# Graph network on one core: self loops on GpSimd by group, projections inside the next sums, ScalarE's order turned, and the load of x split over two phases

**Trace summary.** How to read it: one execution, slowest core, us unless ns; L and a number is a source line. 1 busy time by engine, 2 the same in 40 slices (tenths; PEclk the granted TensorE clock), 3 DMA queues, 4 the chain that set the end, 5 groups by cost and what they waited for, 6 DMA issues and landing times. The chain is left out here.

```text
span 2462.2 us, 36746 instructions
## 1 busy us (share of the span) xinstructions
PE 2051.5 (83%) x9303; PEld 1146.0 (47%) x9304; DVE 1577.9 (64%) x3858; ACT 1209.9 (49%) x1924; POOL 821.4 (33%) x851
## 2 busy tenths in 40 slices
PE   2777779989999999299999999996872787787787
PEld 1333335545555555177777677775551222222223
DVE  5999922321211123377777777776368999999996
ACT  1489802212212222255545454543455777787786
POOL 2777700002202112377777777775000000000000
PEclk9999779989999999599999999998985998898897
DMA  3500010000000010133333333334000000000000
GB/s 128 157 1 1 1 28 2 5 2 1 5 2 1 6 19 18 51 100 105 101 102 102 100 102 104 99 103 83 2 5 1 1 1 9 9 1 9 9 1 20
DMA packets 130493, 98.42 MB, mean 40 GB/s; under 512 B 77115, under 2 KB 115598, under 8 KB 130098
## 3 DMA queue, kind: packets, MB, share of 16 engines
q0 software_dynamic: 22848, 70.61, 10.3%
q1 hardware_dynamic: 103942, 22.74, 5.1%
q10 hardware_dynamic: 3564, 3.40, 0.4%
HBM read 89.41 MB, written 20.03 MB: 44 GB/s over the span
## 5 line engine op out<-in xcount | busy, mean ns | idle before, releaser
L975 PE MATMUL cv_py<-counts,part 125*128 125x500 fp8e4 (+1 forms) x2800 | 540.6, 356 | 12.8 <-DVE counts L1183 12.1
L1335 POOL DMA_INDIRECT gm_hs<-table,gm_slot x416 | 459.3, 1104 | 182.7 <-issue 100.8
L1880 PE MATMUL at_pn<-at_w,heads 125*65 125x500 f32 (+1 forms) x700 | 355.0, 620 | 95.8 <-DVE at_w L2121 95.5
L975 PEld LDWEIGHTS cv_py<-counts,part 125*128 125x128 f16 x2800 | 258.4, 98 | 290.2 <-DVE part L1220 12.5
L1367 PE MATMUL gm_pg<-gm_W,gm_hid 128*128 128x256 f32 x1664 | 389.2, 387 | 0.0
L1367 PEld LDWEIGHTS gm_pg<-gm_W,gm_hid 128*128 128x128 f32 x1664 | 309.6, 191 | 82.4 <-issue 44.6
L1400 ACT ACTIVATE gm_high<-gm_gate 128x1024 f16<-128x1024 f32 x104 | 109.9, 1057 | 275.8 <-DVE gm_gate L1435 275.8
L1082 POOL TENSOR_TENSOR cv_work<-cv_work,row_gamma 125x1024 f32<-125x1024 f32 (+1 forms) x21 | 44.4, 2114 | 598.8 <-ACT cv_work L1118 598.8
L770 PE MATMUL cs_acc<-cs_oh_k,cs_oh_s 128*125 128x500 bf16 x547 | 171.2, 434 | 72.6 <-DVE cs_oh_k L723 37.0
L2121 DVE SCALAR_TENSOR_TENSOR at_w<-at_e,counts 125x500 f32<-125x500 f32 (+1 forms) x350 | 211.9, 623 | 10.2 <-ACT at_e L1986 8.2
L2077 DVE SCALAR_TENSOR_TENSOR at_best<-at_masks,logit,at_best 125x500 f32<-125x500 f32 (+1 forms) x336 | 212.5, 679 | 0.8 <-ACT at_masks L1956 0.8
(11 more groups left out here) (315 smaller groups left out, 2957.6 us busy)
## 6 DMA issues: line engine op xcount, KB each, us to landing
gm_attr_t<-attr_t SPq DMA_DIRECT2D x416, 32.0 KB
attr_t<-in_edge_attr_t POOLq DMA_DIRECT2D x1, 12500.0 KB, 44.5
edge_all<-pairs SPq DMA_DIRECT2D x416, 1.0 KB, 1.6
gm_hs<-table,gm_slot POOLq DMA_INDIRECT x416
X<-in_x ACTq DMA_DIRECT2D x5, 625.0 KB
table<-X SPq DMA_DIRECT2D x6, 500.0 KB
out<-at_y POOLq DMA_DIRECT2D x6, 500.0 KB, 8.2
pairs<-nat SPq DMA_DIRECT2D x1, 768.0 KB
```

Source lines behind the costliest of these rows:

```text
L975: m = nc.tensor.matmul(py[:, g % 2, h, 0:k * P], part[:, i, h * 128:(h + 1) * 128], C[:, i, s0 * P:(s0 + k) * P], start=first and n == 0, ...
L1335: p.indirect_dma_start(out=hs[:, q, j, :], out_offset=None, in_=dram["table"], in_offset=bass.IndirectOffsetOnAxis(ap=slot[:, q, j:j + 1], ...
L1880: nc.tensor.matmul(pn[:, n % 2, 0:k * P], H[:, i, n % 2, :], w[:, u % WB, 0:k * P], start=first, stop=last).then_inc(used, 1)
```

**Starting point.**

- median of 3 runs: 2459.8 us (2459.53 to 2461.39)
- the profiled execution's own time, and its span: 2463.99 us, 2462.2 us
- busy: TensorE matmul, VectorE, ScalarE, GpSimd: 83%, 64%, 49%, 33% of the span
- sums of the four layers, line 975: 2800 matmuls, 540.6 us busy
- projections, line 1020: 400 matmuls, 374.5 us to 990.3 us
- TensorE's wait for the self loops, line 1183: 12.1 us, once
- TensorE's waits for the taken sums, line 1020, until 960 us: 13.5 us, 3 times

**Computes.**

```python
x = _layernorm(x + _L0_gnn_ref(x, L0_gnn_W, L0_gnn_b, edge_index), axis=-1)
x = _layernorm(x + _L1_gnn_ref(x, L1_gnn_W, L1_gnn_b, L1_gnn_gamma, L1_gnn_beta, edge_index), axis=-1)
...
def _L0_gnn_ref(x, W, b, edge_index):
    xt = jnp.einsum('ni,oi->no', x, W) + b
    out = jax.ops.segment_sum(xt[src], tgt, num_segments=num_nodes)
    return out / (deg + 1.0)[:, None]

def _L1_gnn_ref(x, W, b, gamma, beta, edge_index):
    row, col, norm = _gcn_norm(edge_index, n, x.dtype)      # adds the self loops
    for i in range(N_LAYERS):                               # 3
        h = x @ W[i]
        h = jax.ops.segment_sum(h[row] * norm[:, None], col, num_segments=n) + b[i]
        h = (h - mu) * jax.lax.rsqrt(var + LN_EPS) * gamma[i] + beta[i]
        x = jax.nn.relu(h)
```

**Modification.** Four edits. Two of the five loads of x move from `edge_rows` to `slot_tables`. The projection of group g is issued after step 5 of the sums that follow, also across layers, so that PSUM and copy buffers of the sums alternate over all groups of all layers. ScalarE finishes group g before it takes g+1. Self loops go to GpSimd, by group, as soon as that group's sums are done.

```diff
--- before.py
+++ after.py
@@ -77,9 +77,7 @@
             def _(a):
                 a.wait_ge(next_zeroed, 1)
                 load(a, next_i, "dst", 1, next_in)
-                for k in range(NB // XB):
-                    a.dma_start(tab["X"][:, k * XB:(k + 1) * XB, :],
-                                dram["x"][k * XB * P:(k + 1) * XB * P, :].rearrange("(b p) f -> p b f", p=P)).then_inc(tab["x_in"][k], 16)
+                load_x(a, dram, tab, range(0, 3))
 
             @block.sync
             def _(sp):
@@ -139,6 +137,13 @@
                 t.wait_ge(const, 2)
                 t.wait_ge(backs_done, 2)
                 nc.tensor.matmul(ps_back[:], backs[:], ones[:], start=True, stop=True).then_inc(back_sum, 1)
+
+
+def load_x(eng, dram, tab, fifths):
+
+    for k in fifths:
+        eng.dma_start(tab["X"][:, k * XB:(k + 1) * XB, :],
+                      dram["x"][k * XB * P:(k + 1) * XB * P, :].rearrange("(b p) f -> p b f", p=P)).then_inc(tab["x_in"][k], 16)
 
 
 def tile_constants(g, tl):
@@ -515,6 +520,10 @@
         split = lambda t: t.rearrange("p (h t) -> p h t", h=2)
 
         with nc.Block() as block:
+            @block.scalar
+            def _(a):
+                load_x(a, dram, tab, range(3, NB // XB))
+
             @block.gpsimd
             def _(g):
                 g.memset(ones[:], 1.0).then_inc(const, 1)
@@ -821,6 +830,7 @@
 
 
 TABLE_STEPS = (2, 6, 11)
+PROJECT_AT = 5
 
 
 def conv_layers(nc, ctx, dram, tab, rows):
@@ -945,6 +955,24 @@
 
             @block.tensor
             def _(pe):
+
+                def project(l, g):
+
+                    s0, k = GROUPS[g]
+                    S, before = layer(l)[0:2]
+                    pe.wait_ge(S["y_out"], (0 if l else 1) + 2 * (g + 1))
+                    if l and g == 0:
+                        pe.wait_ge(S["w_in"], 16)
+
+                        pe.wait_ge(before["o_out"], NG)
+                    if g >= 2:
+                        pe.wait_ge(S["o_out"], g - 1)
+                    for j in range(k):
+                        for h in range(2):
+                            m = nc.tensor.matmul(po[:, g % 2, j, :], yt[:, g % 2, h, j * P:(j + 1) * P], W[:, h, :],
+                                                 start=h == 0, stop=h == 1)
+                    m.then_inc(S["projected"], 1)
+
                 for L in range(4):
                     S, before, parts, nxt, digits, last_layer = layer(L)
                     if L == 0:
@@ -961,6 +989,8 @@
                         s0, k = GROUPS[g]
                         if g >= 2:
                             pe.wait_ge(S["y_out"], base + 2 * (g - 1))
+                        elif L:
+                            pe.wait_ge(before["y_out"], (1 if L == 1 else 0) + 2 * (NG - 1 + g))
                         if L == 0 and g == 1:
                             pe.wait_ge(tl["done"], 1)
 
@@ -973,7 +1003,7 @@
                             for h in range(2):
                                 for n, part in enumerate(parts):
                                     m = nc.tensor.matmul(
-                                        py[:, g % 2, h, 0:k * P],
+                                        py[:, (L * NG + g) % 2, h, 0:k * P],
                                         part[:, i, h * 128:(h + 1) * 128],
                                         C[:, i, s0 * P:(s0 + k) * P],
                                         start=first and n == 0, stop=last and n == len(parts) - 1)
@@ -996,6 +1026,8 @@
                         step(0, True, False)
                         for i in range(1, NB - 1):
                             step(i, False, False)
+                            if i == PROJECT_AT and (g or L):
+                                project(L if g else L - 1, g - 1 if g else NG - 1)
                             if L == 0 and g == 0 and i in TABLE_STEPS:
                                 tile_tables_tensor(pe, nc, tl, tab["deg"][:], TABLE_STEPS.index(i))
                         with if_dense(pe):
@@ -1006,26 +1038,9 @@
                                 beyond_step(i)
                         step(NB - 1, False, True)
 
-                    def project(g):
-                        s0, k = GROUPS[g]
-                        pe.wait_ge(S["y_out"], base + 2 * (g + 1))
-                        if L and g == 0:
-                            pe.wait_ge(S["w_in"], 16)
-
-                            pe.wait_ge(before["o_out"], NG)
-                        if g >= 2:
-                            pe.wait_ge(S["o_out"], g - 1)
-                        for j in range(k):
-                            for h in range(2):
-                                m = nc.tensor.matmul(po[:, g % 2, j, :], yt[:, g % 2, h, j * P:(j + 1) * P], W[:, h, :],
-                                                     start=h == 0, stop=h == 1)
-                        m.then_inc(S["projected"], 1)
-
-                    sums(0)
-                    for g in range(1, NG):
+                    for g in range(NG):
                         sums(g)
-                        project(g - 1)
-                    project(NG - 1)
+                project(3, NG - 1)
 
             @block.gpsimd
             def _(g_):
@@ -1069,11 +1084,21 @@
                                                  ALU.subtract).then_inc(S["digits_done"], 1)
                                 g_.wait_ge(S["digits_done"], n + 2)
 
+                    def self_loops(g):
+
+                        s0, k = GROUPS[g]
+                        g_.wait_ge(S["summed"], 2 * (g + 1))
+                        g_.wait_ge(loop_made, 1)
+                        for b in range(s0, s0 + k):
+                            g_.tensor_tensor(C[:, b, b * P:(b + 1) * P], C[:, b, b * P:(b + 1) * P], loop16[:],
+                                             ALU.subtract if L else ALU.add, saturate=False).then_inc(loops, 1)
+
                     digits_of(0)
                     for g, (s0, k) in enumerate(GROUPS):
                         if g + 1 < NG:
                             digits_of(g + 1)
                         if L == 0:
+                            self_loops(g)
                             continue
                         g_.wait_ge(S["centred"], g + 1)
                         for n, name, op in ((0, "gamma", ALU.mult), (1, "beta", ALU.add)):
@@ -1082,6 +1107,8 @@
                             m = g_.tensor_tensor(tmp[:, 0:k, :], tmp[:, 0:k, :],
                                                  rows[name][:, L - 1:L, :].broadcast_to((P, k, D)), op)
                             m.then_inc(S["affine"] if n else S["pch"], 1)
+                        if last_layer:
+                            self_loops(g)
 
             @block.scalar
             def _(a):
@@ -1107,7 +1134,7 @@
                                 scale = tab["x_col"][:, h:h + 1]
                             else:
                                 scale = 1.0 / (128 * C1) if L == 1 else tab["unscale"][:, L - 2, h:h + 1]
-                            a.activation(yt[:, g % 2, h, 0:k * P], py[:, g % 2, h, 0:k * P], ACT.Copy,
+                            a.activation(yt[:, g % 2, h, 0:k * P], py[:, (L * NG + g) % 2, h, 0:k * P], ACT.Copy,
                                          scale=scale).then_inc(S["y_out"], 1)
 
                     def normalize(n, g, k, out, src):
@@ -1144,9 +1171,9 @@
 
                     take(0)
                     for g in range(NG):
+                        finish(g)
                         if g + 1 < NG:
                             take(g + 1)
-                        finish(g)
 
             @block.vector
             def _(v):
@@ -1175,13 +1202,6 @@
                         v.wait_ge(S["w_in"], 32)
                     count = [0]
                     for g, (s0, k) in enumerate(GROUPS):
-                        if L in (0, 3) and g == NG - 1:
-
-                            v.wait_ge(S["summed"], 2 * NG)
-                            v.wait_ge(loop_made, 1)
-                            for b in range(NB):
-                                v.tensor_tensor(C[:, b, b * P:(b + 1) * P], C[:, b, b * P:(b + 1) * P], loop16[:],
-                                                ALU.subtract if L else ALU.add, saturate=False).then_inc(loops, 1)
                         v.wait_ge(S["projected"], g + 1)
                         if g:
                             v.wait_ge(S["low"], g)
```

**Estimate beforehand.** The prediction took TensorE to bound the convolutions inside a layer, with gains only at the seams: 9 + 16 + 12 = 37 us, so 2423 us, 8 times in 10 between 2413 and 2437 us.

**After the run.** Change in run time: -1.5%.

The changed kernel takes 2425.9 us (median of 4 runs, 2419.05 to 2428.27) beside 2460.6 us for the kernel before (4 runs, 2459.53 to 2464.32): a ratio of 0.9852, with an interval of 0.9828 to 0.9875, so 31 to 42 us less. The profiled execution has a span of 2422.7 us, 39.5 us under the span before.

A forecast was written before the change was run, and what follows sets the result against it.

The forecast's parts named there:

- Setup: Before the convolutions: ScalarE's queue issuing x sets the phase's end; three of five loads end it near 16.4 us, gaining about 9 us.
- Layer 0 to 1: Between these layers: waits for taken sums and self loops and half-clock matmuls go, a 2 us stall comes; gain about 16 us.
- Layers 1 to 2 and 2 to 3: At these seams: the old wait of some 5.5 us becomes a stall of some 5.4 us at step 5; gain nothing.
- End of layer 3: From the last sums to the end: 44.0 us shrink to 32 us, a gain of 12 us including 5 us of self loops.
- new chain: End of layer 3: group 5's projection at 5.5 us, finishing and take 17.9, projection 2.1, last group 6.6; 32 us.
- have room everywhere: Self loops moved to GpSimd: claimed to fit in its free time throughout the kernel; no size of its own.
- The strongest way to a slower kernel: Inside layers: finishing ahead of taking holds up 24 full groups by 2 us each, about 2471 us; slower at all: 0.03.

**Why the prediction was right, and where it was off.**

The prediction gave 2423 us, with a range of 2413 to 2437 us, and the kernel took 2425.9 us. The main cause of the gain is that TensorE and the last chain of finishing stop waiting at the seams between layers, and that the setup ends earlier; the work itself is unchanged. In the two traces: 10.4 us in the setup, 16.6 us between layers 0 and 1, 10.9 us at the end of layer 3, of 39.5 us in all. Put on one after another, by the traces' time from the weights of layer 0 in place to the last features, moving the self loops to GpSimd gained 16.4 us, issuing the projections inside the next sums another 16.4 us (with the split load, which alone made 1.0 us of it), and ScalarE's order, finishing ahead of taking, lost 4.2 us again.

- **Setup, forecast about 9 us.** Near by luck. That the first phase's end was set by ScalarE's queue, busy 23.0 us with five loads of x, held: with two of them moved and nothing else, the weights of layer 0 were in place 10.7 us earlier. But the three loads that stayed were forecast to end near 16.4 us, at three fifths of the 23.0 us, with the next phase 4 us behind. They ended at 12.74 us, and the next phase began at 19.49 us, 6.75 us later, so another limit took over. The last computation ahead of it is VectorE's test whether the edges are sorted, done at 15.71 us; no run shows whether that is the limit. The two misses nearly cancel: the counting of the edges began 9.9 us earlier.
- **Layer 0 to 1, forecast about 16 us.** Measured 16.6 us. The waits of 2.48 us for the taken sums and of 12.15 us for the self loops went, the matmuls at half clock behind them went, and a stall of 2.25 us came (forecast: about 2). With the loops alone moved, the wait for them was gone too and the convolutions were 16.4 us shorter; with everything but the loops changed, a wait of 8.34 us stayed. So the loops were the binding wait, and the inner projections on their own only bring them forward.
- **Layers 1 to 2 and 2 to 3, forecast nothing.** Measured 0.75 and 0.38 us. TensorE's stalls for the taken sums came as forecast, 5.20 and 5.39 us (forecast 5.4), and the clock falls behind them as it fell behind the old waits: 0.65 in the 5.9 us behind the first, 0.58 in 6.05 us in the kernel before.
- **End of layer 3, forecast 12 us, "with the 5 us of self loops in it".** Measured 10.9 us. The new chain was put at 32 us and took 33.1 us. The projection of group 5 ended 6.3 us after the sums began, not 5.5 us, as TensorE waited 1.22 us for the taken sums. Finishing and take went from 945.36 + 3.72 = 949.1 us to 967.0 us, 17.9 us as forecast, and the last projection and group took 8.9 us where 8.7 us were forecast. The self loops are hardly in it: moved alone they shorten this end by 2.1 us (44.0 to 41.9 us), and with the other edits in place but the loops back on VectorE it takes 32.7 us, no longer than with them on GpSimd, as VectorE then does them while it waits for the last projection. The larger part is ScalarE's turned order: with taking first again this end takes 39.1 us, 6.0 us more.
- **GpSimd's loops "have room everywhere".** Nearly. No other engine waited for them, but in layer 3 those of each group start just ahead of VectorE's second pass and make it 0.18 us longer (1.41 instead of 1.23 us), which lies on the chain.
- **The strongest way to a slower kernel** was that finishing ahead of taking would hold up every group. It did not: inside a layer the only wait of TensorE is the 1.22 us above. But the turned order is no gain either: with taking first again and all else as changed, the convolutions took 4.2 us less in the trace, and the kernel 2417.1 us (four runs, 2413.72 to 2421.61, beside 2419.05 to 2428.27).

What stays open is the exact share of each edit in the timed result: the runs of one kernel scatter by 5 to 11 us, and the edits overlap at the same wait. The inner projections were never run alone.

**What to carry to other kernels.**

Where a pipelined loop keeps its engine busy, read the seams between its rounds: a small job that stands in one engine's program order among the last items (here 5 us of self loops, behind the last but one group's finishing) can hold the next round's first step, though each piece of it could have been done long before, on an idle engine. Two edits that shorten the same wait don't add up, so measure each alone and each taken out. When a limit is lifted, look what sets the time next: here a first phase whose loads were issued 12.8 us earlier let the next one start 10.1 us earlier. When an edit turns the order in which an engine serves two consumers, look at the seams and the tail separately: here the order that shortens the tail by 6 us lengthens the seams by 10 us.

**What the runs showed of the hardware.**

VectorE and GpSimd got in each other's way in layer 3. VectorE's pass over 125 x 1024 took 1.23 us in the kernel before; beside GpSimd's self loops it took 1.41 us, and four of these loops took 2.48 us, where they took 1.49 us in layer 0, with VectorE idle:

```profile
937.99 2.48 POOL L1093 TENSOR_TENSOR counts<-counts,cv_loop 125x125 fp8e4<-125x125 fp8e4 x4
938.07 1.41 DVE L1231 SCALAR_TENSOR_TENSOR cv_a<-cv_work,X 125x1024 f32<-125x1024 f32 x1 [6.99 <-POOL cv_work L1107]
```

VectorE loses 0.18 us and GpSimd 0.99 us. One of the four loops took 1.40 us, the other three 0.40 to 0.41 us: GpSimd's first loop, begun 0.08 us ahead, seems to finish, VectorE then runs its whole pass, and the other loops follow. The Trainium skill, page "SBUF — State Buffer", section "Who interferes with whom", states that a VectorE instruction with two SBUF inputs contends with a GpSimd instruction that reads SBUF, and that the port pair which the two engines share is an exclusive lock. This trace agrees, with the 0.18 and 0.99 us above.

The granted clock did not answer to the length of a wait alone as the traces show it: behind a wait of 2.25 us (the changed kernel, layer 0 to 1) it stayed at 1.00 in the next 5 us, behind one of 2.50 us (the loops alone moved) it was 0.59 in the next 4.1 us. The work ahead of the two waits differs, and no run here tells which of it matters.
